# Loading the fourth image after the whole first image is stored, in a gated channel kernel

**Profile.** One profiled execution on the slowest core, in us unless ns is written; L12 is line 12 of the kernel. 1 busy time (PEld: TensorE's weight loads), 2 busy tenths in 40 slices (PEclk: granted clock), 3 DMA queues, 4 the chain that ended last, 5 costly groups with the idle time before them and its releaser, 6 DMA issues.

```text
span 205.4 us, 1209 instructions; the slowest of 8 cores (200.1 to 205.4 us)
## 1 busy us (share of the span) xinstructions
PE 152.5 (74%) x352; PEld 72.7 (35%) x352; DVE 71.0 (35%) x81; ACT 73.0 (36%) x89; POOL 4.4 (2%) x11
## 2 busy tenths in 40 slices
PE   0002539999999999999999999999999999600000
PEld 0000424444644544464445445444544454100000
DVE  1093010323223429522322873043249295200000
ACT  0085397764300099951007996300393000000000
POOL 8000000000000000000000000000000000000000
PEclk9999999988888888888888888888888888855555
DMA  4899999999999999999999999999999999999994
GB/s 117 194 303 319 367 341 329 360 345 333 327 357 335 341 325 399 380 360 306 217 348 297 313 309 278 370 399 353 359 353 338 346 351 351 345 356 358 327 410 165
DMA packets 6613, 67.17 MB, mean 327 GB/s; under 512 B 720, under 2 KB 720, under 8 KB 1744
## 3 DMA queue, kind: packets, MB, share of 16 engines
q1 hardware_dynamic: 6464, 67.11, 96.9%
q10 hardware_dynamic: 144, 0.01, 0.0%
HBM read 33.56 MB, written 33.55 MB: 327 GB/s over the span
## 4 chain that ended last, share of the span: by engine, by line
PE 44%; DMA 35%; ACT 3%; DVE 2%; issue 2%; SPq 1%; DVEq 0%; ACTq 0%
PE att L355 40%; DMA img<-x 22%; DMA out<-img 13%; ACT sum_junk L205 2%; PE z_left L329 2%; PE z_left L324 1%; DVE img L277 1%; PE z_right L345 1%; PE z_left L337 1%; SPq L143 1%; ACT prob L217 0%; DVE left_rep L258 0%; DVE prob L270 0%; ACT tanh_q L212 0%; DVE half_q L263 0%
## 5 line engine op out<-in xcount | busy, mean ns | idle before, releaser
L355 PE MATMUL att<-img,prob 128*128 128x512 f32 x256 | 137.8, 705 | 1.0 <-DVE prob L270 1.0
L355 PEld LDWEIGHTS att<-img,prob 128*128 128x128 f32 x256 | 56.3, 224 | 72.1 <-issue 72.1
L277 DVE SCALAR_TENSOR_TENSOR img<-att,img 128x1024 f32<-128x1024 f32 x32 | 39.1, 1223 | 80.3 <-PE att L355 80.3
L205 ACT ACTIVATE sum_junk<-img 128x2048 bf16<-128x2048 f32 x32 | 61.1, 1909 | 9.8 <-DMA img<-x 8.0
L324 PE MATMUL z_left<-band_q,left_rep 128*128 128x256 f32 x16 | 6.3, 508 | 21.9 <-DVE left_rep L258 21.9
L223 ACT ACTIVATE gain<-z_right,half_bias 128x2 f32<-128x2 f32 x4 | 1.0, 262 | 58.3 <-PE z_right L345 58.3
L292 DVE TENSOR_SCALAR img<-img,gain 128x4096 f32<-128x4096 f32 x8 | 18.5, 2350 | 0.4
L324 PEld LDWEIGHTS z_left<-band_q,left_rep 128*128 128x128 f32 x16 | 3.6, 244 | 25.0 <-issue 24.9
L212 ACT ACTIVATE tanh_q<-z_left,half_bias 128x258 f32<-128x258 f32 x4 | 1.9, 477 | 12.9 <-PE z_left L329 12.9
L205 ACT ACTIVATION_READ_ACCUMULATOR sum_junk<-img 128x1 f32 x32 | 6.0, 187 | 0.0
L329 PEld LDWEIGHTS z_left<-left_rep,band_q 128*128 128x128 f32 x32 | 5.7, 251 | 0.4
(11 more groups left out here) (15 smaller groups left out, 11.1 us busy)
## 6 DMA issues: line engine op xcount, KB each, us to landing
img<-x SPq DMA_DIRECT2D x14, 2048.0 KB, 33.7
out<-img SPq DMA_DIRECT2D x14, 2048.0 KB, 27.2
img<-x SPq DMA_DIRECT2D x4, 1024.0 KB, 13.6
out<-img SPq DMA_DIRECT2D x4, 1024.0 KB, 27.9
taps<-conv ACTq DMA_DIRECT2D x1, 6.0 KB, 9.0
```

The source lines that it names most:

```text
L205: nc.scalar.activation(sum_junk[:, :], img[:, n % SLOTS, FIRST_TILE[side] + t, s * SUM:(s + 1) * SUM], ACT.Copy, accum_out=into[:, t, s:s ...
L277: nc.vector.scalar_tensor_tensor(xl, att[:, (n * G + g) % GBUF], 1.0, xl, ALU.add, ALU.mult)\
L355: att_mm = nc.tensor.matmul(att[:, group % GBUF, d, :], prob[:, n % 2, c, d * P:(d + 1) * P], img[:, n % SLOTS, c, g * GC:(g + 1) * GC], s ...
```

**Timings so far.**

| what | value |
|---|---|
| time, median of 3 runs | 206.62 us |
| span of the profiled execution, slowest core | 205.4 us |
| spans of the eight cores in it | 200.1 to 205.4 us |
| TensorE busy (matmul) | 152.5 us, 74% |
| VectorE busy | 71.0 us, 35% |
| ScalarE busy | 73.0 us, 36% |
| image queue, share of the 16 DMA engines | 96.9% |
| moved | 67.17 MB at 327 GB/s |

**Computes.**

```python
xl, xr = jnp.split(x, 2, axis=1)
g = jnp.mean(xl, axis=(2, 3)).reshape(N, 1, Ch)
q = jax.nn.sigmoid(_conv1d(g, w_q, b_q))[:, 0, :]
qk = q[:, :, None] * q[:, None, :]
qk = jax.nn.softmax(qk.reshape(N, Ch * Ch), axis=-1).reshape(N, Ch, Ch)
value = xl.transpose(0, 2, 3, 1).reshape(N, H * W, Ch)
att = jnp.einsum('npc,ncd->ndp', value, qk).reshape(N, Ch, H, W)
x1 = xl * att
gl = jnp.mean(xr, axis=(2, 3)).reshape(N, 1, Ch)
al = jax.nn.sigmoid(_conv1d(gl, w_loc, b_loc)).reshape(N, Ch, 1, 1)
x2 = xr * al + xr
return jnp.concatenate([x1, x2], axis=1) + x
```

**Patch.** In the body of SyncE the waits for the stores of the right half move ahead of the issue of the load of the left half. With four images and three buffers this code runs once, for n = 0. Nothing else differs.

```diff
                 if n + SLOTS < N:
-                    for stored in left_stored[n]:
+
+                    for stored in left_stored[n] + right_stored[n]:
                         sp.wait_ge(stored, 16)
                     load(n + SLOTS, "left")
-                    for stored in right_stored[n]:
-                        sp.wait_ge(stored, 16)
                     load(n + SLOTS, "right")
```

**Outcome.** The edit cost 0.57% of the run time.

The changed kernel took 207.49 us (median of 22 runs, 205.45 to 209.65), the kernel before 206.01 us beside it (22 runs, 205.32 to 208.03). The ratio is 1.0057, with a 95% interval of 1.0038 to 1.0076: the change costs 0.6%, some 1.2 us (0.8 to 1.6). The medians are of all runs, the ratio only of those in the fast state: in some executions the cores of a die run longer at a lower granted clock, whatever the kernel.

What follows compares the result with a forecast made beforehand. The prediction took the DMA queue to bound the kernel: a drain of 3.0 us and a start of about 1 us make 4 us; something comes off, so 3.5 us more, 210.1 us, with 206.8 to 213.0 us as the range.

Steps and rivals of the forecast that it cites:

- That the DMA queue bounds the kernel, and idle microseconds are added to the end: Whole kernel: DMA engines are nine tenths busy or more in nearly every slice, so time with nothing queued lengthens the run.
- That a drain costs 3.0 us and a start 1 us: At the fourth image's loads: the queue drains (3.0 us, read from the kernel's end) and starts again (about 1 us).
- That 0.5 us come off, since the last stores no longer share the memory with reads: First image's last right stores: without reads beside them something comes off the 4 us, leaving 3.5 us more.
- held back to about 109 us: Left load of the fourth image: issued at 95.1 us before, forecast to wait until about 109 us, with nothing else queued.
- The rival: Around the hole: memory shared among cores sets the rate, a quicker rate fills it, about 206.8 us; within 1% had 0.28.

**Why the prediction was wrong in its size.**

The forecast was 3.5 us more (210.1 us), with a chance of 0.67 for slower by over 1%; measured were 1.2 us (0.8 to 1.6), at a ratio of 1.0057 (1.0038 to 1.0076), so within 1%, which had 0.28. The main cause of the measured outcome: the change lets the DMA queue run dry for 4.3 us (a hole; mean of the cores, from the DMA share between 88 and 112 us), which is paid in full, but it also takes away a slow stretch of stores, and with it 3.3 us come back (in those 24 us the cores moved only 0.33 MB less, 1.0 us at 350 GB/s).

- **That the DMA queue bounds the kernel, and idle microseconds are added to the end.** Right. The DMA share after the hole is near 1.0 until the last drain, and a kernel that kept the early load but waited for it before the next one had 4.6 us more of idle DMA and took 4.4 us longer (ratio 1.0210, 1.0143 to 1.0278).
- **That a drain costs 3.0 us and a start 1 us.** The sum is about right, 4.0 us forecast and 4.3 us measured, but in part by luck, since the two terms were off in opposite ways. On core 1 the last 16 KB packet of the stores ended at 104.5 us, the load was issued at 105.0 us, and its first packet began at 107.1 us. On the eight cores 1.5 to 2.9 us (2.1 us in the mean) passed between last and first packet, 0.9 to 2.3 us of that after the issue, where the forecast had 1 us in all; the rest of the hole, 2.2 us where the forecast had 3.0 us, is engines that ended before the last one or began behind the first.
- **That 0.5 us come off, since the last stores no longer share the memory with reads.** This is the step that failed: the direction was right, but 3.3 us came off. Before, with the load of the fourth image behind them, the stores ran at 218 to 268 GB/s from 95 to 104 us on core 0, where the changed kernel's ran at 350 GB/s; that alone is (350 - 229) x 3 us + (350 - 218) x 3 us + (350 - 268) x 3 us, over 350 GB/s, or 2.9 us. In the mean of the eight cores the rate over these 9 us was 255 GB/s, which makes 2.4 us; the rest came mostly behind the hole, where the loads ran somewhat faster than before. So the stores were also done sooner: the load was forecast to be held back to about 109 us, where these stores had landed before, and was issued at 104.1 us on that core (103.4 us in the mean of the eight, where before the wait for the same stores ended at 106.8 us). The page before told of it only in its GB/s line, by a 306 and a 217 behind a 399, a 380 and a 360, at a DMA share of nine tenths. The prediction read the share, in which a slow engine looks like a full one.
- **The rival: that the rate is set by memory shared among cores, the stores land sooner without the load, and the time stays.** It was half right. The stores did land 3.4 us sooner, stores with a load behind them are slow only with other cores at work, and behind its hole a core goes faster for some microseconds (431 GB/s on core 0 from 107 to 110 us). But this gives back three quarters of the hole and not all of it.

That the load behind the stores makes the slow stretch rests on six runs with all cores at work: it is there wherever a load stands behind the stores (the kernel before, one with only one of the two left tiles loaded early, one with the early load kept and a wait for it before the next), and gone in the three that hold the loads back. With one tile early, and so with the slow stretch and almost no hole, the time was that of before (ratio 1.0013, 0.9976 to 1.0049). No run had neither the slow stretch nor a hole, so the 3.3 us are read from rates and not timed by themselves.

Where the slow stretch comes from is settled in part. With one core alone it is gone (429 to 439 GB/s throughout, 16 KB packets at 0.611 us), with four cores of one die it is there (191 GB/s). So it is no property of one core's queue alone. The Trainium skill, HBM Reference, section Specifications (TRN2), says that the two cores of a pair share the memory's bandwidth, and gives about 425 GB/s for a core alone and about 358 GB/s with both streaming; the runs here agree (429 to 439 and 350 GB/s). It is tempting to say that reads of one core slow the stores of its neighbour below that share, but the trace of the kernel before speaks against it: the packets became slow on all eight cores between 95.5 and 97 us, though the loads had been issued at anything from 89.3 us (core 1, whose stores then ran at full rate for 6 us more) to 95.1 us (core 0), and no engine of any core had marked its part of the last store as complete before 100.7 us. By these marks, only stores were moving in the first microseconds of the slow stretch, and the loads were waiting. What a waiting load does to stores, and only with other cores at work, stays open.

**What to carry to other kernels.**

A wait that lets a saturated DMA queue run dry costs its idle time, here 4 us for each drain: keep some work queued behind the last transfer; 2 MB were enough here on seven cores of eight. Before pricing such a wait, look at GB/s beside the DMA share: a stretch at full share and two thirds of the rate is time already lost, and a change that reorders transfers there may give it back. And a load that was issued earlier but stood behind stores in the same queue did not arrive earlier here (119.8 us, against 119.2 us when it was issued 11 us later).

**What was not expected of the hardware.**

- Stores with loads queued behind them fell from 350 to about 200 GB/s for each core, when other cores did the same at the same time; 16 KB packets went from 0.75 to 1.25 us. The other way round, from loads to stores, there was no such stretch: the page before shows 399 GB/s in the slice at 77 to 82 us, where the stores follow the first loads.
- A core alone moved 400 GB/s over its whole span, and the same kernel with the same four images took 169.7 us in place of 206 to 210 us.
- After a load was issued into an empty queue, 0.9 to 2.5 us passed until its first packet, and which it was went with the order within a pair of cores (0 and 1, 2 and 3, and so on). In the changed kernel, in its two variants with a longer wait and in the kernel with a hole behind the early load, the core of a pair that issued first waited 0.93 to 1.00 us, and the one that issued second 1.6 to 2.5 us, in all 16 pairs. Why is not shown.
